# Value products turned round into four 32-partition blocks, and layer norms applied on ScalarE

### What is the reference?

```
x = x + attn_a(layernorm(x))      # norm1; q, k, v, g; 16 heads of 16; decay-masked scores; group norm; silu gate; wo
                                  # then norm2 and silu(h@w1) * (h@w2) @ w3
x = x + ffn(layernorm(x))         # (w - 128) * scale; silu(gate) * up; down
x = x + scan(layernorm(x))        # delta, B, C by projection; h = exp(delta*A)*h + delta*x*B; y = sum(h*C) + D*x
x = x + ffn(layernorm(x))
# inside attn_a, per head:
ret = einsum((q @ k.T) * decay_mask, v);  ret = (ret - mean) * rsqrt(var + eps)
```

### Which lines change?

The state and value products swap operands: `retain` and the values become stationary, the queries and `probs` moving, so that bank 0 holds the result with features on partitions. Values are kept in `vpad`, each head pair as 16 values, 16 zeros, 16 values, so that a 32-column slice has one head's values and zeros for its neighbour. Four such products write four 32-partition blocks of the bank. ScalarE copies the result, and four transposes turn it back. The layer norms are applied on ScalarE as `scale * x + shift`, with `shift = -mean * rstd` made in two more operations on GpSimd. The lists of all engines are ordered anew; `dve_score` waits for a coarser signal of the value products.

```diff
-                    last = nc.tensor.matmul(banks[0][:, t * D + g * P:t * D + (g + 1) * P], qTd[:, g, tok],
-                                            retain[:, t, g, :], start=t == 0 and g == 0, stop=False,
+                    last = nc.tensor.matmul(banks[0][:, g * T + t * P:g * T + (t + 1) * P], retain[:, t, g, :],
+                                            qTd[:, g, tok], start=t == 0 and g == 0, stop=False,
...
-        def pe_values(pe, c, f, pair):
-            pe.wait_ge(probs_made, 8 * c + 4 * f + 2 * pair + 2)
-            for rg in (2 * pair, 2 * pair + 1):
-                for t in range(TT):
-                    for par in range(2):
-                        h = f * 8 + rg * 2 + par
-                        o = (t * 2 + par) * P
-                        last = nc.tensor.matmul(banks[0][:, t * D + h * DH:t * D + (h + 1) * DH],
-                                                probs[:, rg, o:o + P], vtok[:, t, h * DH:(h + 1) * DH],
-                                                start=False, stop=True, skip_group_check=True)
+        def pe_values(pe, c, f):
+            pe.wait_ge(probs_made, 8 * c + 4 * f + 4)
+            for t in range(TT):
+                for par in range(2):
+                    o = (t * 2 + par) * P
+                    for rg in range(4):
+                        last = nc.tensor.matmul(banks[0][32 * rg:32 * rg + 32, f * T + t * P:f * T + (t + 1) * P],
+                                                vpad[:, t, 4 * f + rg, DH * par:DH * par + 2 * DH],
+                                                probs[:, rg, o:o + P], start=False, stop=True, skip_group_check=True)
             last.then_inc(probs_used, 1)
+        def pe_values_turn(pe, c):
+            pe.wait_ge(ret_copied, c + 1)
+            for ft in range(FT):
+                for tt in range(TT):
+                    last = nc.tensor.transpose(banks[0][:, tt * D + ft * P:tt * D + (ft + 1) * P],
+                                               retT[:, ft, tt * P:(tt + 1) * P], ident)
+            last.then_inc(ret_turned, 1)
...
+        def act_values(act, c):
+            act.wait_ge(probs_used, 2 * (c + 1))
+            nc.scalar.activation(retT.rearrange("p f t -> p (f t)"), banks[0][:], ACT.Copy).then_inc(ret_copied, 1)
...
-                nc.vector.tensor_scalar(n.nrm[:, tt, :], src[:, tt, :], n.mv[:, tt, 0:1],
-                                        n.rstd[:, first + tt:first + tt + 1],
-                                        ALU.subtract, ALU.mult).then_inc(n.done["normed"], 1)
+                nc.scalar.activation(n.nrm[:, tt, :], src[:, tt, :], ACT.Identity,
+                                     bias=n.shift[:, first + tt:first + tt + 1],
+                                     scale=n.rstd[:, first + tt:first + tt + 1]).then_inc(n.done["normed"], 1)
...
             nc.gpsimd.tensor_tensor(n.rstd[:], n.var[:], const("half")[:, 0:n.var.shape[1]],
                                     ALU.pow).then_inc(n.done["rstd"], 1)
+            nc.gpsimd.tensor_tensor(n.minus[:], n.mv[:, :, 0], const("minus"), ALU.mult).then_inc(n.done["minus"], 1)
+            pool.wait_ge(n.done["rstd"], c + 1)
+            pool.wait_ge(n.done["minus"], c + 1)
+            for k in range(n.vars):
+                nc.gpsimd.tensor_tensor(n.shift[:, k * TT:(k + 1) * TT], n.minus[:], n.rstd[:, k * TT:(k + 1) * TT],
+                                        ALU.mult).then_inc(n.done["shift"], 1)
...
         def pe_step(pe, i, low):
+            pe_down(pe, i - 2, f2, 5)
+            pe_ret_turn(pe, i - 1)
+            pe_project(pe, i - 1)
+            pe_norm_turn(pe, i - 2, n4)
+            pe_collect(pe, i - 3, 5)
             pe_norm_turn(pe, i - 1, n2)
...
+            pe_values(pe, i, 1)
             pe_gate_up(pe, i - 1, f2, 5, low)
-            pe_down(pe, i - 1, f2, 2)
-            pe_down(pe, i - 1, f2, 3)
-            pe_down(pe, i - 1, f2, 4)
-            pe_ret_turn(pe, i)
-            pe_down(pe, i - 1, f2, 5)
-            pe_project(pe, i)
-            pe_collect(pe, i - 2, 5)
-            pe_collect(pe, i - 2, 6)
-            pe_norm_turn(pe, i - 1, n4)
+            pe_values_turn(pe, i)
```

More of the change, by code:

```diff
@@ L44 @@
               headmask=(2688, 2816), even=(2816, 2817), odd=(2817, 2818), chunkdecay=(2818, 2820),
-              half=(2820, 2824))
-NCONST = 2824
+              half=(2820, 2824), minus=(2824, 2826))
+NCONST = 2826
 RING = 3
@@ L75, in shape_constants @@
     put("half", -0.5)
+    put("minus", -1.0)
     return c.astype(np.float32)
@@ L89, in __init__ @@
         self.full, self.hi, self.lo = parts
-        self.stats, self.mv, self.var, self.rstd = small
+        self.stats, self.mv, self.var, self.rstd, self.minus, self.shift = small
         self.gains, self.twice = gains, twice
         self.vars = 2 if twice is not None else 1
-        steps = ["stats", "aggr", "var", "rstd", "normed", "turned", "hi", "lo"]
+        steps = ["stats", "aggr", "var", "rstd", "minus", "shift", "normed", "turned", "hi", "lo"]
         steps += ["full"] if self.keep else []
@@ L215, in program @@
         gated = sb("gated", [P, TT, D])
+        with ExitStack() as until_steps:
+            dr_hi, dr_lo = sb("dr_hi", [P, T], F32R, until_steps), sb("dr_lo", [P, T], F32R, until_steps)
         nrm_ffn, nrm_scan = sb("nrm_ffn", [P, TT, D]), sb("nrm_scan", [P, TT, D])
@@ L224, in program @@
         kdec = sb("kdec", [P, TT, D])
-        vtok = sb("vtok", [P, TT, D])
+        vpad = sb("vpad", [P, TT, HEADS // 2, 3 * DH])
+        vtok = vpad[:].rearrange("p t j (s e) -> p t j s e", s=3)[:, :, :, 0:3:2, :]
         kvmask = sb("kvmask", [P, TT, FT, P])
         probs = sb("probs", [P, 4, 512])
-        squares = probs[:, 0, :]
+        squares = probs[:, 1, :]
+        retT = probs[:, 0, :].rearrange("p (f t) -> p f t", f=FT)
         rscr, rvar, rstd = (sb(name, [P, TT * HEADS]) for name in ("rscr", "rvar", "ret_rstd"))
@@ L401, in pe_outer @@
                     last = nc.tensor.matmul(banks[0][:, o:o + P], kdec[:, tt, f * P:(f + 1) * P],
-                                            vtok[:, tt, f * P:(f + 1) * P], start=True, stop=True)
+                                            vtok[:, tt, 4 * f:4 * f + 4], start=True, stop=True)
             last.then_inc(outer_made, 1)
@@ L584, in act_keys_values @@
             act.wait_ge(kv_made, TT * c + tt + 1)
-            nc.scalar.activation(vtok[:, tt, :], banks[2 * tt][:, D:2 * D], ACT.Copy).then_inc(v_copied, 1)
+            if c == 0 and tt == 0:
+                act.wait_ge(cleared, 1)
+            nc.scalar.activation(vtok[:, tt], banks[2 * tt][:, D:2 * D].rearrange("p (j s e) -> p j s e", s=2, e=DH), ACT.Copy).then_inc(v_copied, 1)
         @per_chunk
@@ L705, in dve_norm_stats @@
             dve.wait_ge(*n.src_ready(c))
+            after(dve, n.done["shift"], n.vars * c)
             src = n.src(c)
@@ L720, in dve_norm_apply, with act_norm_apply @@
         @per_chunk
-        def dve_norm_apply(dve, c, n):
-            dve.wait_ge(n.done["rstd"], c + 1)
+        def act_norm_apply(act, c, n):
+            act.wait_ge(n.done["shift"], n.vars * (c + 1))
             if n is n1:
-                after(dve, n2.done["turned"], c)
+                after(act, n2.done["turned"], c)
             elif n is n3:
-                after(dve, n4.done["turned"], c)
+                after(act, n4.done["turned"], c)
             elif n is n4:
-                dve.wait_ge(n3.done["turned"], c + 1)
+                act.wait_ge(n3.done["turned"], c + 1)
             elif n is n5:
-                after(dve, n5.done["turned"], c)
+                after(act, n5.done["turned"], c)
             else:
-                dve.wait_ge(n1.done["turned"], c + 1)
+                act.wait_ge(n1.done["turned"], c + 1)
             src = n.src(c)
@@ L735, in dve_norm_apply, with act_norm_twice @@
             for tt in range(TT):
-                nc.vector.tensor_scalar(n.nrm[:, tt, :], src[:, tt, :], n.mv[:, tt, 0:1],
-                                        n.rstd[:, first + tt:first + tt + 1],
-                                        ALU.subtract, ALU.mult).then_inc(n.done["normed"], 1)
+                nc.scalar.activation(n.nrm[:, tt, :], src[:, tt, :], ACT.Identity,
+                                     bias=n.shift[:, first + tt:first + tt + 1],
+                                     scale=n.rstd[:, first + tt:first + tt + 1]).then_inc(n.done["normed"], 1)
         @per_chunk
[L741 to L744, removed]
+        def act_norm_twice(act, c):
+            act.wait_ge(n1.done["shift"], 2 * (c + 1))
+            after(act, xz_added, c)
+            after(act, n2.done["normed"], TT * c)
             src = n1.src(c)
             for tt in range(TT):
-                nc.vector.tensor_scalar(xn[:, tt, :], src[:, tt, :], n1.mv[:, tt, 0:1], n1.rstd[:, tt:tt + 1],
-                                        ALU.subtract, ALU.mult).then_inc(n1.done["plain"], 1)
```

(257 more changed lines are left out.)

200 lines of the change are left out of this document (24 added, 176 removed).

### What does the profiler show before the change?

The page is one execution under the profiler, slowest core; times in us unless marked ns, Lnnn a source line. Parts: engine busy times, 40 slices in busy tenths (PEclk is TensorE's granted clock), DMA queues, the critical chain, the costliest instruction groups (busy, mean ns, idle before and its releaser), DMA issues.

```text
span 757.8 us, 11805 instructions
## 1 busy us (share of the span) xinstructions
PE 649.6 (86%) x4384; PEld 589.0 (78%) x4384; DVE 587.1 (77%) x1264; ACT 296.3 (39%) x619; POOL 390.8 (52%) x270
## 2 busy tenths in 40 slices
PE   0776988989979998999899999999999987964747
PEld 0675987878969997999799878998898976954626
DVE  4645966699658998897979887996898879965743
ACT  3402201732236434643274327532653254425311
POOL 0102111476445865585457644773567547855950
PEclk9955999897789999998999989996998899985858
DMA  8500000322004210421032103220222022203200
GB/s 318 176 0 1 1 1 1 93 76 56 2 3 127 70 42 8 135 70 43 1 114 80 61 1 114 70 70 1 86 70 64 21 68 91 81 2 125 89 23 15
DMA packets 26922, 46.82 MB, mean 62 GB/s; under 512 B 2800, under 2 KB 9456, under 8 KB 26736
## 3 DMA queue, kind: packets, MB, share of 16 engines
q1 hardware_dynamic: 26864, 46.05, 18.9%
HBM read 43.68 MB, written 2.36 MB: 61 GB/s over the span
## 4 chain that ended last, share of the span: by engine, by line
PE 59%; DVE 19%; issue 8%; POOL 6%; DMA 4%; ACT 4%; SPq 1%; POOLq 0%; DVEq 0%; ACTq 0%
PE bank L299 25%; PE bank L351 13%; PE bank L446 8%; DVE hbuf L939 5%; PE bank L509 4%; PE bank L418 4%; DVE n_stats L708 2%; POOL hbuf L986 2%; PE bank L317 2%; DVE gated L736 2%; DMA xr<-x_dram 2%; POOL hbuf L998 1%; POOL n_rstd L965 1%; ACT bank L640 1%; DMA raw_qkvg<-w_qkvg_dram 1%
## 5 line engine op out<-in xcount | busy, mean ns | idle before, releaser
L939 DVE TENSOR_TENSOR_SCAN hbuf<-bank,hstate,hbuf 128x256 f32<-128x256 f32 x256 | 177.5, 735 | 20.9 <-ACT bank L640 14.6
L986 POOL TENSOR_TENSOR hbuf<-du,b_rep 128x1024 f32<-128x1024 f32 x64 | 151.9, 2380 | 76.1 <-DVE du L928 46.6
L640 ACT ACTIVATE bank<-delta,a_neg 128x256 f32<-128x256 f32 x256 | 111.7, 469 | 134.8 <-DVE hbuf L939 132.0
L998 POOL TENSOR_TENSOR hbuf<-hbuf,c_rep 128x1024 f32<-128x1024 f32 x64 | 151.8, 2373 | 5.2
L299 PE MATMUL bank<-in_f_hi,gu_hi 128*128 128x256 f32 x384 | 118.6, 334 | 12.8 <-DVE hid L766 6.5
L351 PE MATMUL bank<-dn_int,hid 128*128 128x256 f32 x384 | 107.3, 422 | 1.4 <-DVE hid L766 1.3
L299 PE MATMUL bank<-in_f_lo,gu_hi 128*128 128x256 f32 x384 | 106.8, 303 | 0.0
L299 PEld LDWEIGHTS bank<-in_f_hi,gu_hi 128*128 128x128 f32 x384 | 81.8, 213 | 20.9 <-DVE hid L766 10.5
L567 ACT ACTIVATE hid<-bank,gate_half 128x256 f32<-128x256 f32 x96 | 44.9, 468 | 118.3 <-PE bank L299 118.3
L351 PEld LDWEIGHTS bank<-dn_int,hid 128*128 128x128 f32 x384 | 75.3, 209 | 12.8 <-DVE hid L766 2.0
L509 PE MATMUL bank<-cst,hbuf 128*128 128x128 f32 x512 | 75.1, 298 | 11.4 <-POOL hbuf L998 11.4
(11 more groups left out here) (155 smaller groups left out, 1313.4 us busy)
## 6 DMA issues: line engine op xcount, KB each, us to landing
b_rep<-bc_dram SPq DMA_DIRECT2D x64, 256.0 KB, 3.4
c_rep<-bc_dram SPq DMA_DIRECT2D x64, 256.0 KB, 3.4
xr<-x_dram SPq DMA_DIRECT2D x8, 256.0 KB, 5.9
out_dram<-xr SPq DMA_DIRECT2D x8, 256.0 KB, 2.1
raw_w<-w_dram SPq DMA_DIRECT2D x2, 768.0 KB, 11.3
raw_gu<-w_gu_dram SPq DMA_DIRECT2D x2, 768.0 KB, 12.6
raw_qkvg<-w_qkvg_dram SPq DMA_DIRECT2D x2, 512.0 KB, 7.1
cst<-consts_dram SPq DMA_DIRECT2D x1, 1024.0 KB, 9.5
```

What stands on the lines that cost most here:

```text
L640: nc.scalar.activation(banks[6][:, ft * T:(ft + 1) * T], delta[:, c % 2, ft, :], ACT.Exp, scale=a_neg[:, k:k + 1]).then_inc(decay_made, 1)
L939: nc.vector.tensor_tensor_scan(h, banks[6][:, ft * T:(ft + 1) * T], h, hstate[:, n, ft:ft + 1], ALU.mult, ALU.add).then_inc(scanned, 1)
L986: nc.gpsimd.tensor_tensor(hbuf[:, g % 3], du[:].unsqueeze(1).to_broadcast([P, 2, FT, T]), b_rep[:, g % RING].unsqueeze(2).to_broadcast([P, ...
L998: nc.gpsimd.tensor_tensor(h, h, c_rep[:, g % RING].unsqueeze(2).to_broadcast([P, 2, FT, T]), ALU.mult).then_inc(outs_made, 1)
```

### How long did it take before?

| what | value |
|---|---|
| median of 3 runs | 754.52 us (754.48 to 763.75) |
| profiled execution: time, span | 759.6 us, 757.8 us |
| TensorE matmul busy | 649.6 us (86%) |
| VectorE busy | 587.1 us (77%) |
| GpSimd busy | 390.8 us (52%) |
| ScalarE busy | 296.3 us (39%) |
| value products, matmul (L446) | 512 records, 69.9 us, 282 ns mean |
| chain that ended last | PE 59%, of which the value products 8%; DVE 19% |

### Faster or slower?

Run time went down by 1.5%.

The changed kernel took 740.19 us (median of 4 runs, 739.3 to 742.55) against 754.5 us: a ratio of 0.9848, 95% interval 0.981 to 0.9886. It is faster, by 1.5%.

A forecast was written before the change was run, and what follows sets the result against it. TensorE was taken to bound the steady part: 754.5 us less 24 for value products over some seven chunks, plus 7 for waits, gives 737. Predicted time 736 us, range 714 to 758.

The forecast's parts named there:

- Blocks side by side: Value products on TensorE: four column blocks run together at about 0.05 us a record, 3.2 us a chunk; 3.4 us saved.
- the turn alone gains nothing: Value products: a record streaming 128 columns and loading 32 costs about the same as today's, some 0.11 us.
- The other side: Column blocks run one after another, values stay at 7 us, boundary waits grow; near 768 us, slower by over 2% 0.11.
- The layer norm work leaving VectorE counts only where TensorE waits for a norm: Steady part: TensorE bounds at 77.29 busy us in 80, VectorE has 69.30, so relieving VectorE counts only at those waits.
- The charge of 1 us a chunk for waits: Steady chunks: longer norm chain and less work to fill the wait before the projection cost 7 us in all.
- the longer norm chain: Layer norms: more GpSimd steps behind the 0.81 us power, perhaps 0.8 us, and ScalarE's two applications instead of VectorE's 0.75.
- the emptier place behind the turn of the gated values: New order puts the projection directly behind that turn, with less to fill the wait; within the 1 us a chunk.
- The start and the end of the kernel I leave as they are: Filling and emptying of the kernel: no change in time was counted for either.
- 24 - 7 = 17: Some seven TensorE-bound chunks: 24 us saved by the value products, less 7 us charged for waits.
- The sum of 737: Whole kernel: 754.5 us less 24 for the value products plus 7 for waits.

### Why was the prediction right, and which terms were off?

**Main cause.** The kernel went from 754.5 to 740.2 us because the value products take 2.46 us of TensorE a chunk in place of 7.06, turn back included. With that part alone, in the old order (but for the place of the first products) and with the norms left on VectorE, the kernel took 736.6 us: ratio 0.971 (0.965 to 0.978), against 0.985 (0.981 to 0.989) for the whole change. With the whole change and only the loop over the output blocks exchanged, so that the products are slower again, it took 758.0 us. The layer norms on ScalarE and the new order together add nothing to the gain: in the old order the norms cost 28 us by themselves (783.3 against 755.7 us) and 28 on top of the products (764.8), and the new order gets about 25 of them back.

The forecast was 736 us, with 0.56 for a gain of over 2% and 0.33 for one within 2%. The gain was 1.5%, so the time was close and the likelier of the two cases did not come.

**Blocks side by side: right, and undersized.** The prediction said that the turn alone gains nothing on TensorE, and that the gain hangs on four output blocks running together. With the loops exchanged so that neighbouring products write one block, a run of 32 records grew from 1.01 to 2.39 us and the kernel from 740.2 to 758.0 us. I had allowed 0.05 us a record; it is 0.032, so the saving was 4.6 us a chunk and not 3.4. The Trainium skill, page "TensorEngine Tiling (Array Packing)", section "Performance Considerations", names this very exchange of operands for a narrow streamed side (32 wide: swap and four column tiles). The section "Theoretical Speedup" of the same page of the Trainium skill gives up to 4 times for a dimension of 32; this trace has 3.48 to 1.01 us for 32 records, 3.4 times, of which the running side by side is 2.39 to 1.01, 2.4 times.

**The other side: overpriced.** With the blocks one after another the kernel was to take 768 us, with products of 7 us a chunk. That run measured 4.8 us of products and 758.0 us, because a record with a load of 32 columns takes 0.075 us even when its neighbours share its block, and not 0.11. So "the turn alone gains nothing" was too strong for TensorE: 4.8 us and 0.45 for the turn back are still less than 7.06.

**"The layer norm work leaving VectorE counts only where TensorE waits for a norm": right for the total, not for the steady part.** With the products alone VectorE kept its norms, was busy 68.9 of 76 us in a chunk, and the kernel was not slower than the whole change. But in the six steady chunks TensorE stood idle for 55.8 us there and for 40.3 with the whole change, and the norms are not the difference: the waits for a norm's application are 12.9 and 12.8 us. Those for the masked scores and the hidden layer, other work of VectorE, are 21.4 and 4.3. Whether the norms' move or the new order shortened them was not tried.

**The charge of 1 us a chunk for waits: too small, and half of it for the wrong wait.** TensorE's idle time in six steady chunks rose by 14 us, 2.3 a chunk. I blamed the longer norm chain and the emptier place behind the turn of the gated values. The waits for a norm's application stayed (13.3 us before, 12.8 after). The projection's wait behind the turn did grow, from 3.5 to 10.1 us, 1.1 a chunk; the turn's own wait for the gated values, which I had not priced, grew from 0.3 to 8.9. With the place behind the turn filled again the hole moved to other waits, and the kernel took 738.5 us.

**A term that was missing: the clock.** Length x (1 - granted clock) over the six chunks fell from 38.7 to 24.1 us between the two traces, a gain of 2.4 us a chunk, about as much as the waits took. In the trace of before every steady chunk has a mean clock of 0.83 to 0.96, a mixture of 2.4 and 1.2 GHz; afterwards three of six have 0.98 or 1.00, and with the products alone three of six had 1.00. TensorE is busy for less of each chunk in these rows; more than that they do not show. Nor is the clock why the medians differ. Over the whole kernel the same sum fell only from 86 to 79 us, because the end lost more after the change (a clock of 0.79, 0.82 before), and the trace of before is one with a low mean clock, 0.885. Other executions of the kernel before at 0.893, the mean clock of the changed kernel's trace, took 753.0 to 755.0 us. The kernel with the products alone ran at a mean clock of 0.92 to 0.93, so its lead over the whole change may in part be the clock's.

**"The start and the end of the kernel I leave as they are": the step that failed.** Steady chunks gave 28 us in the traces, more than the 24 - 7 = 17 forecast for them; the emptying took 7.5 us longer (151.1 to 158.5) and the way up 1.3. With the products alone the end took 150.6 us, with the norms alone 156.1, and in the new order with the norms back on VectorE 157.1: each of the two lengthens it in these lists. So the norms and the new order bought 11 us in the steady chunks and lost 12.7 at the two ends. The sum of 737 came close because these errors cancelled.

What stays open: what each norm's move costs in a list made for it. In the new order with the norms back on VectorE the kernel took 780.0 us, but every list that I changed has places chosen by me.

### What carries over to other kernels?

When a matmul streams few columns past a full-width load, swap the operands, put the outputs in different 32-partition blocks, and issue neighbours to different blocks: the order of that loop was worth 18 us of 740 here. A shorter operation in a tuned, hand-ordered kernel needs its place checked first: the same products gave 759.6 or 736.6 us, depending on the place of one list entry. With only eight chunks, count what a new order does to filling and emptying too; 11 us won in the middle were lost there.

### What did the runs show of the hardware that was not expected?

A VectorE operation of 0.19 us can last as long as a GpSimd one. The group norm's root in the changed kernel, VectorE's timeline:

```profile
344.79 0.19 DVE L899 SCALAR_TENSOR_TENSOR rscr<-rscr,rvar 128x32 f32<-128x32 f32 x1
345.02 2.39 DVE L902 SCALAR_TENSOR_TENSOR ret_rstd<-rscr,ret_rstd 128x32 f32<-128x32 f32 x1
347.44 0.19 DVE L897 TENSOR_TENSOR rscr<-ret_rstd 128x32 f32<-128x32 f32 x1
```

and GpSimd's at that time:

```profile
345.00 2.35 POOL L1017 TENSOR_TENSOR hbuf<-du,b_rep 128x1024 f32<-128x1024 f32 x1 [2.44 <-DMA b_rep<-bc_dram]
```

It began 0.02 us after GpSimd's operation and ended 0.06 us after it. The same happens once in each of four other chunks (2.27 to 2.35 us): the two operations of this form, of which the root's three Newton steps have one each, take 11.0 and 8.8 us in all, against 4.6 and 4.6 in the kernel before, where each of them took 0.19 us. The Trainium skill, page "GPSIMD Engine Reference", section "1. Specifications", says that GpSimd shares its memory interfaces with VectorE and contends with operations that have two inputs in SBUF. The trace agrees: this operation has two. How much of the 8.9 us wait for the gated values is due to it was not tried; with the products alone no root operation was stretched, and that wait was still 6.9 us.
